# A two-layer recurrent block on one core: the feed-forward network moved into the first preparation, its gate into the first attention, and the regrouped copies of the second attention dropped

## The chip, the cores and the metric

The program runs on one core of one Trainium2 chip. The metric is the device time of one execution in microseconds, lower is better. Three runs of the kernel before gave a median of 1894.88 us (1894.84 to 1896.95). TensorE is called PE, VectorE DVE, ScalarE ACT, GpSimd POOL and SyncE SP, as in the profile.

## The reference, cut to what matters

The input x is 8 x 512 x 128 in float32. Two layers each add the product of an attention and a gate:

```
xn = layernorm(x)
s  = attention0(l2norm(xn) * gamma)          # 8 heads of 128, causal
g  = silu(ternary_ffn(xn))                   # 128 -> 512 -> 128, exact gelu between
x  = x + s * g
xn = layernorm(x)
s  = layernorm(attention1(xn) @ Wo + bo + xn)   # 16 heads of 8, key- and query-side relative positions
g  = silu(mixture_of_16_experts(xn))
x  = x + s * g
```

`_ternary_linear` divides its input by its root mean square (plus 1e-8) and multiplies by a weight rounded to -1, 0 or 1, with half of the mean absolute weight as threshold. The root mean square of the hidden 512 values is thus a factor per token that can be applied after the second product.

## The kernel before

All of x (`X`) and the sum of the layer (`S`) stay in SBUF, as 32 tiles of 128 tokens. Numbers are split into a float16 high and a float16 low part, and a product is made of the three (or two) products of parts. The program is a row of blocks with a barrier between them; in a block each engine has its own instruction stream, and semaphores order them.

1. `l0_prepare` (L163). Four rounds `c` of 8 tiles: statistics of `X` on DVE, normalised copy `XC` (L116), its own statistics for the norms, then `Z` (input of the attention) and `U` (input of the network), 16 small `tensor_scalar` a round (L265, L266). PE turns them (L311), ACT takes the high and DVE the low part. POOL makes the attention's weights (L214, L217).
2. `l0_attention` (L325). A slot for each of 64 pairs of batch and head (`all_slots`). PE goes first, ACT makes the exponentials (L435, L438), POOL the low parts (L395), DVE maxima and sums. `keep` (L398) copies the finished sum of a batch from `Sb` to `S` (L401).
3. `l0_ffn` (L622). Ternary weights, then 8 chunks of 512 tokens: `up` (L685, L687), Gelu twice (L722 high part, L723 float32), POOL `Hl` (L664), DVE squares and their sums (L760, L766), `down` (L697) and a product with ones for the sum of squares (L702). At the end 32 Silu (L730), the product with `S` (L780) and the sum with `X` (L670).
4. `l1_prepare` (L806). Normalised `XN`, turned; for each of 8 chunks the queries and keys (`project`) in high and low part `hs`, and the values. SP writes `hs` to `q_stack` and `k_stack`. A second, regrouped copy `hx` of each (L993 on DVE, L910 on POOL), where every fourth token stands together, goes to `q_groups` and `k_groups`. `XN` itself is kept in HBM (L888).
5. `l1_attention` (L1079). Four tiles `t` of 128 queries per batch, 16 slots `i` each. `first` (L1286) makes scores for 32 keys in one of four PSUM banks `A`; ACT and DVE split them into `S1H` and `S1L` (L1373, L1402), and a bank is free when L1402 has read it. `scores` (L1307) adds the query-side term and brings the keys to the partitions; then exponentials, POOL's low part (L1257) and `values`. `spread_k` (L1461, DVE) and `spread_q` (L1239, POOL) multiply the loaded rows `kc` and `qc` by the mask `gm` into `kd` and `qd`, four quarters a batch each: key quarters 0 to 2 of the next batch in its last tile (slots 5, 9 and 13), quarter 3 in slot 0 of the next. The loads are in SP's order, written by hand in `load` (L1197).
6. `l1_project` (L1492) and `l1_experts`, with `XN` read back (L1535).

The mask of `spread` before, whose innermost run is 4 elements:

```
n = src.shape[2]
return (dst.rearrange("p h (a j) -> p h a j", j=JG),
        src.unsqueeze(3).to_broadcast([P, H1, n, JG]),
        gm[:, :].unsqueeze(1).unsqueeze(1).to_broadcast([P, H1, n, JG]))
```

Of the kernel before, what the change touches and what calls it, by code (L numbers as in the profile page):

```python
# [57 lines left out]
def build(nc, ins, out):  # L58
    ctx = ExitStack()
    with ctx:  # L60
# [30 lines left out]

        qx_d = scratch("q_groups", (H1, D1, 4, BATCH, SEQ), F16)
        kx_d = scratch("k_groups", (H1, D1, 4, BATCH, SEQ), F16)
        xn_d = scratch("xn_keep", (TOK, DIM), F32)
# [3 lines left out]

        layer0(nc, sb, pb, sem, finished, ins, X, S, ident, ident_bf, ones_bf)
        layer1(nc, sb, pb, sem, ins, out, X, S, ident, ident_bf, ones_bf, (q_d, k_d, qx_d, kx_d, v_d, rb_d, ctx_d, xn_d))  # L100


# [41 lines left out]
def layer0(nc, sb, pb, sem, finished, ins, X, S, ident, ident_bf, ones_bf):  # L144
    with ExitStack() as st:
        ZH = sb("ZH", [P, TOK], F16, st)
        ZL = sb("ZL", [P, TOK], F16, st)
        UH = sb("UH", [P, TOK], F16, st)
        UL = sb("UL", [P, TOK], F16, st)
# [5 lines left out]
        wupT = sb("wupT", [P, FF], F32, st)  # L155
        wdnT = sb("wdnT", [P, FT, P], F32, st)
        l0_prepare(nc, sb, pb, sem, ins, X, S, ident, ident_bf, ones_bf,
                   ZH, ZL, UH, UL, MH, ML, NH, NL, cmask, wupT, wdnT)
        l0_attention(nc, sb, pb, sem, S, ident_bf, ones_bf, ZH, ZL, MH, ML, NH, NL, cmask)
        l0_ffn(nc, sb, pb, sem, finished, X, S, UH, UL, wupT, wdnT)  # L160


def l0_prepare(nc, sb, pb, sem, ins, X, S, ident, ident_bf, ones_bf,  # L163
               ZH, ZL, UH, UL, MH, ML, NH, NL, cmask, wupT, wdnT):

    with ExitStack() as st:
        XC = sb("XC", [P, TILES, DIM], F32, st)
        Z = sb("Z", [P, 2, CT, DIM], F32, st)
        U = sb("U", [P, 2, CT, DIM], F32, st)
        stats = sb("stats0", [P, TILES, 6], F32, st)  # L170
        statsn = sb("statsn", [P, TILES, 6], F32, st)
        mv = sb("mv0", [P, TILES, 2], F32, st)
        mvn = sb("mvn0", [P, TILES, 2], F32, st)
# [7 lines left out]
        woT = sb("woT", [P, H0, P], F32, st)  # L181
        cmf = sb("cmf", [P, 2, P], F32, st)
        eps = sb("eps0", [P, 1], F32, st)
        tp = [pb(f"tp{i}", [P, 512], F32, st) for i in range(4)]
        wp = [pb(f"wp{i}", [P, 512], F32, st) for i in range(2)]
        x_in = [sem(f"x_in{c}") for c in range(CH)]
        w_in, g_in, k_in = sem("w_in"), sem("g_in"), sem("k_in")
# [9 lines left out]
        with nc.Block() as block:  # L197
# [26 lines left out]
            def _(dve):  # L224
                step = Chain(dve, dve_step)
                nc.vector.memset(eps[:, :], 1e-5).then_inc(eps_ok, 1)
                nc.vector.memset(Z[:, :, :, 0:1], Z0)

                def lows(c):

                    for i in range(4):
# [1619 lines left out]
```

## Time and profile before

| what | us |
|---|---|
| median of 3 runs | 1894.88 |
| the profiled execution | 1901.74 |
| its span in the trace | 1900.0 |
| PE busy | 1608.2 (85%) |
| DVE busy | 1540.4 (81%) |
| ACT busy | 1260.4 (66%) |
| POOL busy | 1212.0 (64%) |

The span is that of one execution with the profiler on. Busy time is an average over stages with different limits, so the stages are read one by one: from the barrier that ends one to the barrier that ends the next, which engine is nearly always busy, and what the others wait for. Matmuls overlap, so the distance between the starts of two of them is their cost, and not the duration in their row.

### The profile page before, as it was taken

To read this page: it belongs to the slowest core of one execution; us is meant where nothing else is said; L and a number is where in the kernel's file an instruction comes from. 1 tells how busy PE (TensorE), PEld (TensorE's weight loads), DVE (VectorE), ACT (ScalarE), POOL (GpSimd) and SP (SyncE) were. 2 spreads that over 40 slices of the span, in tenths; PEclk is the share of its full clock that TensorE was granted. 3 is DMA by queue.
4 is the path that set the end of the run, shared out by engine and by line. 5 is a ranking of instruction groups with operands and counts; after the bars stand their busy time and mean duration, and the time that the engine had idled before them with its cause. 6 is when DMAs were issued, how large, how long until landed. Compare 5 with 4: busy or idle time off the path is not lost. (4 is left out here: it accounts for less than half of the span.)

```text
span 1900.0 us, 80769 instructions
## 1 busy us (share of the span) xinstructions
PE 1608.2 (85%) x34082; PEld 1330.8 (70%) x34082; DVE 1540.4 (81%) x2819; ACT 1260.4 (66%) x2475; POOL 1212.0 (64%) x932
## 2 busy tenths in 40 slices
PE   1599999999554249899898998989989899749996
PEld 1377777777342139799898998989989899744553
DVE  7777777777887488999989899999999999365556
ACT  1366666666454339788787887978878788625443
POOL 3054445545564127878787887878878788717843
PEclk9999999999776669999999999999999999969998
DMA  3000000000004930110011100111001100040001
GB/s 105 1 2 1 0 0 0 0 0 1 1 1 148 326 71 9 31 33 21 19 29 31 33 20 19 29 32 32 21 16 32 31 16 4 11 133 1 1 1 45
DMA packets 119582, 62.07 MB, mean 33 GB/s; under 512 B 58720, under 2 KB 116576, under 8 KB 119296
## 3 DMA queue, kind: packets, MB, share of 16 engines
q1 hardware_dynamic: 118064, 55.28, 10.6%
q8 instruction: 255, 4.18, 1.0%
q0 software_dynamic: 672, 2.10, 0.3%
q10 hardware_dynamic: 560, 0.26, 0.1%
q14 instruction: 31, 0.25, 0.0%
HBM read 32.06 MB, written 25.56 MB: 30 GB/s over the span
## 5 line engine op out<-in xcount | busy, mean ns | idle before, releaser
L1257 POOL TENSOR_TENSOR PL<-PF,PH 128x512 f16<-128x512 f32 x512 | 665.6, 1316 | 185.6 <-ACT PF L1383 184.9
L1381 ACT ACTIVATE PH<-B 128x512 f16<-128x512 f32 x512 | 305.7, 597 | 113.0 <-PE B L1327 113.0
L1402 DVE TENSOR_TENSOR S1L<-A,S1H 128x512 f16<-128x512 f32 x512 | 332.5, 680 | 52.8 <-ACT S1H L1373 52.7
L1373 ACT CAST S1H<-A 128x512 f16<-128x512 f32 x512 | 303.2, 592 | 89.6 <-PE A L1303 89.0
L1322 PEld LDWEIGHTS B<-qd,toep_bwd 128*128 128x128 f16 x8192 | 280.3, 96 | 62.8 <-issue 3.0
L395 POOL TENSOR_TENSOR PL<-PF,PH 128x384 f16<-128x384 f32 (+1 forms) x192 | 190.9, 995 | 202.0 <-ACT PF L438 198.0
L1327 PE MATMUL B<-idh,S1L 128*128 128x64 f16 x4096 | 310.2, 194 | 0.0
L1327 PE MATMUL B<-idh,S1H 128*128 128x64 f16 x4096 | 309.6, 193 | 0.2 <-issue 0.2
L1383 ACT ACTIVATE PF<-B 128x512 f32<-128x512 f32 x512 | 303.4, 593 | 0.7
L1409 DVE TENSOR_REDUCE mq<-S1H 128x16 f32<-128x2048 f16 x128 | 290.9, 2273 | 0.0
L1322 PE MATMUL B<-qd,toep_bwd 128*128 128x32 f16 x8192 | 285.6, 177 | 0.0
L1297 PE MATMUL A<-kbd,qst 128*128 128x128 f16 x2048 | 203.0, 223 | 92.8 <-DVE kd L1466 59.0
L1327 PEld LDWEIGHTS B<-idh,S1L 128*128 128x128 f16 x4096 | 260.6, 98 | 0.0
L1327 PEld LDWEIGHTS B<-idh,S1H 128*128 128x128 f16 x4096 | 258.4, 98 | 0.3 <-issue 0.3
L1303 PE MATMUL A<-kd,toep_fwd 128*128 128x64 f16 x4096 | 210.0, 194 | 0.0
L1317 PE MATMUL B<-dm,ones_bf 128*128 128x512 bf16 x512 | 195.5, 382 | 0.5 <-ACT PF L1383 0.4
L1297 PEld LDWEIGHTS A<-kbd,qst 128*128 128x128 f16 x2048 | 123.3, 99 | 97.6 <-issue 63.0
L1303 PEld LDWEIGHTS A<-kd,toep_fwd 128*128 128x128 f16 x4096 | 174.7, 99 | 0.0
L477 DVE TENSOR_REDUCE mx<-AXP 128x1 bf16<-128x512 f32 (+3 forms) x256 | 113.2, 486 | 31.2 <-PE AXP L550 31.0
L1341 PE MATMUL O<-S,PH 128*128 128x17 f16 x2048 | 135.3, 171 | 2.4 <-POOL PL L1257 2.4
L1343 PE MATMUL O<-S,PL 128*128 128x9 f16 x2048 | 133.3, 167 | 0.0
L1428 DVE TENSOR_TENSOR dm<-ident_bf,mx 128x1024 bf16<-128x1024 bf16 x64 | 126.8, 1981 | 2.3
(268 smaller groups left out, 4147.5 us busy)
## 6 DMA issues: line engine op xcount, KB each, us to landing
q_stack<-hs SPq DMA_DIRECT2D x16, 256.0 KB, 3.6
q_groups<-hx SPq DMA_DIRECT2D x16, 256.0 KB, 3.3
k_stack<-hs SPq DMA_DIRECT2D x16, 256.0 KB, 3.3
k_groups<-hx SPq DMA_DIRECT2D x16, 256.0 KB, 3.3
S<-k_groups SPq DMA_DIRECT2D x32, 128.0 KB, 2.8
qst<-q_stack SPq DMA_DIRECT2D x16, 256.0 KB, 3.0
kbd<-k_stack SPq DMA_DIRECT2D x64, 64.0 KB, 2.1
S<-q_groups SPq DMA_DIRECT2D x32, 128.0 KB, 2.8
```

Source lines behind the costliest of these rows:

```text
L395: nc.gpsimd.tensor_tensor(PL[:, h % NP, o0:o1], PF[:, h % 2, o0:o1], PH[:, h % NP, o0:o1], ALU.subtract).then_inc(p_low, 1)
L1257: nc.gpsimd.tensor_tensor(PL[:, g, r, :, o], PF[:, j % NP32], PH[:, g, r, :, o], ALU.subtract).then_inc(pl_ok, 1)
L1297: nc.tensor.matmul(bank[:, 4 * q:4 * q + 4, :], qst[:, q, t * P:(t + 1) * P], kbd[:, q, :, i * KC:(i + 1) * KC], start=(q == 0), stop=Fals ...
L1303: mm = nc.tensor.matmul(bank[:, :, a * JG:(a + 1) * JG], fwd[:, y:y + P], kd[:, :, r:r + JG], start=False, stop=(a == KC // JG - 1), skip_ ...
L1317: nc.tensor.matmul(bank[:, :], ones_bf[:, :], dm[:, g, :, half * QC:(half + 1) * QC], start=True, stop=False, skip_group_check=True)
L1322: nc.tensor.matmul(v[:, :, a * JG:(a + 1) * JG], bwd[:, y:y + P], qd[:, t % 2, g * HG:(g + 1) * HG, l:l + JG], start=False, stop=False, sk ...
L1327: mm = nc.tensor.matmul(v[:, h, :], part[:, t % 2, g * HG + h, r * P:(r + 1) * P], idh[:, half * QC:(half + 1) * QC], start=False, stop=(h ...
L1373: nc.scalar.copy(S1H[:, t % 2, :, i * KC:(i + 1) * KC], A[i % NA][:, :].rearrange("p (h c) -> p h c", h=H1)).then_inc(s1_hi, 1)
L1381: nc.scalar.activation(PH[:, g, r, :, half * QC:(half + 1) * QC], bank, ACT.Exp, scale=SM1)
L1383: nc.scalar.activation(PF[:, j % NP32], bank, ACT.Exp, scale=SM1).then_inc(p_ready, 1)
L1402: nc.vector.tensor_tensor(S1L[:, t % 2, :, o], A[i % NA][:, :].rearrange("p (h c) -> p h c", h=H1), S1H[:, t % 2, :, o], ALU.subtract).the ...
L1409: nc.vector.tensor_reduce(mq[:, q, :], S1H[:, t % 2, :, q * P:(q + 1) * P], AX.X, ALU.max)\
```

## The change

`l0_ffn` is gone. Its ternary weights are made on POOL at the start of `l0_prepare`, and its 8 chunks run there, together with the turning of `Z` and `U`, now also in 8 chunks of 4 tiles. The order on PE is `turned(c)`, `weights`, `up(c - 1)`, `down(c - 2)`. `XC` and its statistics are gone: the norms come from the variance of `X`, and `Z` and `U` are made from `X` in one operation with two scalars. The squares on DVE are replaced by Gram matrices on PE (`GR`, three matmuls beside each two of `DP`), whose diagonals DVE masks and adds up. `DP` and `GR` have one bank each. `S` starts as the network's output.

In `l0_attention` ACT takes the root `rr` at the start; DVE scales `S` by its reciprocal in the first four slots; ACT makes 4 Silu over 8 tiles each after slot 5 of the first batch; POOL waits for them in slot 6; `keep` multiplies `S` by `Sb` and adds it to `X`.

`l1_prepare` writes no `hx` and no `XN`. In `l1_attention` each of the four rows of partitions of `kc` (now two buffers of one quarter) and `qc` (one quarter) is loaded with all 128 tokens of the quarter from `k_stack` and `q_stack`, and the mask `gmk` has 128 elements in a row. `l1_project` makes `XN` anew on POOL.

```diff
+                def scaled(c):
+                    if c >= 2:
+                        dve.wait_ge(tp_ok, 2 * (c - 1))
+                    for i in range(KT):
+                        k = c * KT + i
+                        nc.vector.tensor_scalar(Z[:, c % 2, i, 1:DIM], X[:, k, 1:DIM], mv[:, k, 0:1], za[:, k:k + 1],
+                                                ALU.subtract, ALU.mult)
+                        u = nc.vector.tensor_scalar(U[:, c % 2, i], X[:, k, :], mv[:, k, 0:1], ub[:, k:k + 1],
+                                                    ALU.subtract, ALU.mult)
+                    u.then_inc(zu_ok, 1)
...
+                def keep(c):
+                    t = slice(c * KT, (c + 1) * KT)
+                    dve.wait_ge(dn_ok, c + 1)
+                    nc.vector.tensor_copy(S[:, t, :], DP[:, :].rearrange("p (t c) -> p t c", t=KT)).then_inc(y_ok, 1)
+                    step(nc.vector.tensor_tensor(diag[:, :, :], GR[:, :].rearrange("p (t c) -> p t c", t=KT),
+                                                 bc_mid(ident[:, :], KT), ALU.mult))
+                    nc.vector.tensor_reduce(ss[:, t], diag[:, :, :], AX.X, ALU.add).then_inc(y_ok, 1)
...
+                for c in range(1, NCK + 2):
+                    if c + 1 < NCK:
+                        scaled(c + 1)
+                    if 2 <= c < NCK:
+                        lows(c)
+                    if c <= 3:
+                        gammas(c - 1)
+                    if WP_AT <= c < WP_AT + 4:
+                        weights_low(c - WP_AT)
+                    if c >= 2:
+                        keep(c - 2)
...
+                def down(c):
+                    pe.wait_ge(hl_ok, (c + 1) * FT)
+                    if c >= 1:
+                        pe.wait_ge(y_ok, 2 * c)
+                    for k in range(KT):
+                        o = slice(k * P, (k + 1) * P)
+                        for f in range(FT):
+                            hh, hl = Hh[:, c % 2, f, o], Hl[:, c % 2, f, o]
+                            first, last = f == 0, f == FT - 1
+                            nc.tensor.matmul(DP[:, o], hh, td[:, f, :], start=first, stop=False)
+                            nc.tensor.matmul(GR[:, o], hh, hh, start=first, stop=False)
+                            nc.tensor.matmul(GR[:, o], hh, hl, start=False, stop=False)
+                            nc.tensor.matmul(DP[:, o], hl, td[:, f, :], start=False, stop=last)
+                            mm = nc.tensor.matmul(GR[:, o], hl, hh, start=False, stop=last)
+                    mm.then_inc(dn_ok, 1)
...
-                    nc.gpsimd.tensor_copy(S[:, bass.ds(b * LT, LT), :], Sb[:, :, :]).then_inc(s_kept, 1)
+                    t = bass.ds(b * LT, LT)
+                    nc.gpsimd.tensor_tensor(S[:, t, :], S[:, t, :], Sb[:, :, :], ALU.mult).then_inc(s_kept, 1)
+                    pool.wait_ge(s_kept, b + 1)
+                    nc.gpsimd.tensor_tensor(X[:, t, :], X[:, t, :], S[:, t, :], ALU.add)
...
+                    if isinstance(b, int) and b == 0 and h == GATE_AT + 1:
+                        pool.wait_ge(gate_ok, CH)
...
+                def gates():
+                    for c in range(CH):
+                        t = slice(c * CT, (c + 1) * CT)
+                        act.wait_ge(pre_ok, c + 1)
+                        nc.scalar.activation(S[:, t, :], S[:, t, :], ACT.Silu).then_inc(gate_ok, 1)
...
+                nc.scalar.activation(rr[:, :], ss[:, :], ACT.Sqrt, scale=1.0 / FF).then_inc(rms_ok, 1)
...
+                    nc.vector.tensor_tensor(S[:, t, :], S[:, t, :], bc_last(rr[:, t], P), ALU.mult).then_inc(pre_ok, 1)
...
-                        sp.wait_ge(hx_hi, n + 1)
-                        sp.wait_ge(hx_ok, n + 1)
-                        halves(dx[:, :, :, c, :], hx[:, n % 4], order, c, hx_out[n % 4])
-                    if c == NCK - 2:
-                        sp.wait_ge(xn_ok, CH)
-                        sp.dma_start(xn_d.rearrange("(t p) n -> p t n", p=P), XN[:, :, :]).then_inc(xn_out, 16)
...
-            n = src.shape[2]
-            return (dst.rearrange("p h (a j) -> p h a j", j=JG),
-                    src.unsqueeze(3).to_broadcast([P, H1, n, JG]),
-                    gm[:, :].unsqueeze(1).unsqueeze(1).to_broadcast([P, H1, n, JG]))
+            return dst, src, bc_mid(gmk[:, :], H1)
...
+                def key_rows(b, q):
+                    wait_for(sp, kd_ok, b * LT + q - 1)
+                    o = slice(q * P, (q + 1) * P)
                     for j in range(JG):
+                        sp.dma_start(kc[q % 2][32 * j:32 * j + 32], kg[b, :, :, o]).then_inc(kc_in[q % 2], 16)
+                def query_rows(b, t):
+                    wait_for(sp, qd_ok, b * LT + t)
+                    o = slice(t * P, (t + 1) * P)
                     for j in range(JG):
+                        sp.dma_start(qc[32 * j:32 * j + 32], qg[b, :, :, o]).then_inc(qc_in, 16)
...
+                def rest_of(b, following):
+                    query_rows(b, 1)
+                    value_rows(b, 0)
+                    query_rows(b, 2)
+                    value_rows(b, 1)
+                    if following:
+                        queries(b + 1, 0)
+                    query_rows(b, 3)
+                def load(b):
+                    if not (isinstance(b, int) and b == 0):
+                        key_rows(b, 0)
+                        key_rows(b, 1)
+                        rest_of(b - 1, True)
...
+                    query_rows(b, 0)
+                    key_rows(b, 2)
+                    if not (isinstance(b, int) and b == 0):
+                        keys(b, 0)
+                    key_rows(b, 3)
+                    keys(b, 1)
+                    queries(b, 1)
+                    bounds(b)
...
+                for t in range(TILES):
+                    i = nc.gpsimd.tensor_scalar(XN[:, t, :], X[:, t, :], mvx[:, t, 0:1], rstdx[:, t:t + 1],
+                                                ALU.subtract, ALU.mult)
```

## Rows read from the trace of the kernel before

**Rows 1.** Windows by stage: length, busy us of PE, PEld, DVE, ACT, POOL, PEclk, DMA, GB/s.

```profile
0.00:79.00 79.00, 18.89 (x96) 17.31 (x96) 62.73 (x274) 14.77 (x29) 16.47 (x10) 1.00 0.24 63
79.00:480.00 401.00, 393.04 (x4672) 295.69 (x4672) 303.76 (x896) 260.05 (x577) 195.31 (x201) 0.99 0.00 1
480.00:576.00 96.00, 51.01 (x386) 35.37 (x386) 79.79 (x89) 45.63 (x100) 61.44 (x42) 0.75 0.00 1
576.00:669.00 93.00, 30.70 (x208) 18.56 (x208) 57.69 (x170) 37.14 (x60) 20.79 (x19) 0.65 0.79 246
669.00:1656.00 987.00, 919.18 (x27136) 850.81 (x27136) 895.90 (x1056) 803.72 (x1537) 790.60 (x554) 0.97 0.10 25
1656.00:1708.00 52.00, 19.67 (x192) 18.88 (x193) 32.45 (x183) 10.06 (x15) 8.82 (x4) 0.60 0.44 128
```

**Rows 2.** Timeline (start us, us, engine line op): ends and starts of stages.

```profile
479.62 0.61 POOL L401 COPY S<-Sb 128x512 f32<-128x512 f32 x1 [3.52 <-DVE Sb L499]
...
669.45 0.90 SPq L1202 DMA_DIRECT2D S<-k_groups  x2
```

**Rows 3.** Timeline of the network's stage: the Gelu pairs and the matmuls of `down`.

```profile
487.44 0.60 ACT L722 ACTIVATE Hh<-UP 128x512 f16<-128x512 f32 x1 [5.61 <-PE UP L687]
...
488.41 0.61 ACT L722 ACTIVATE Hh<-UP 128x512 f16<-128x512 f32 x1
...
545.02 0.22 PE L697 MATMUL DP<-td,Hl 128*128 128x128 f16 x1
...
546.08 0.22 PE L697 MATMUL DP<-td,Hh 128*128 128x128 f16 x1
```

**Rows 4.** Timeline: eight float32 transposes in the first and in the second preparation.

```profile
20.72 1.97 PE L311 MATMUL tp<-ident,Z 128*128 128x128 f32 x8 [20.72 <-DMA wdnT<-in_w_downT]
...
603.13 1.07 PE L1037 MATMUL tq<-ident,XN 128*128 128x128 f32 x8
```

**Rows 5.** Timeline of the first preparation: DVE's normalisation without and beside POOL's operation.

```profile
9.77 2.14 DVE L116 TENSOR_SCALAR XC<-X,mv,rstd 128x128 f32<-128x128 f32 x8
...
25.67 5.31 POOL L217 TENSOR_TENSOR wqkv<-wgam 128x3072 f32<-128x3072 f32 x1
25.89 7.04 DVE L116 TENSOR_SCALAR XC<-X,mv,rstd 128x128 f32<-128x128 f32 x8
```

**Rows 6.** Groups of instructions and one timeline row: Silu over 8 tiles, a table load.

```profile
L1761 ACT ACTIVATE Y<-Y 128x1024 f32<-128x1024 f32 x4 | 4.0, 1046 | 0.2 <-DVE Y L1793 0.2
...
1713.54 1.28 ACT L1752 ACT_TABLE_LOAD   x1
```

**Rows 7.** Second preparation: DMA busy tenths in 40 slices of 576 to 669, then timeline.

```profile
DMA  2277100000399999999999999999999999999994
...
606.76 1.07 ACT L922 CAST XH<-tq 128x512 f16<-128x512 f32 x2
...
616.25 0.71 ACT L948 CAST vo<-vf 128x512 f16<-128x512 f32 x1 [1.28 <-DMA v_split<-vo]
...
645.88 2.27 DVE L1024 TENSOR_TENSOR tl<-tf,th 128x2040 f16<-128x2040 f32 x1
...
663.08 0.80 SPq L893 DMA_DIRECT2D rel_bound<-rb  x1
```

**Rows 8.** Windows (columns as in Rows 1): inside a batch and at its end.

```profile
750.00:780.00 30.00, 29.88 (x904) 27.69 (x900) 27.88 (x29) 26.64 (x52) 25.91 (x18) 1.00 0.13 31
780.00:810.00 30.00, 24.30 (x682) 21.95 (x679) 29.58 (x32) 20.27 (x38) 24.33 (x16) 0.94 0.08 21
```

**Rows 9.** L1466: durations ns min/median/max; then a float16 operation with one source.

```profile
L1466 DVE TENSOR_TENSOR kd<-S,gm x32: 2285/2968/5689, 673.9 to 1516.0; 128x2048 f16<-128x2048 f16 x32
...
648.19 0.48 DVE L1026 TENSOR_SCALAR toep_fwd<-th,side 128x1020 f16<-128x1020 f16 x1
```

**Rows 10.** Timeline of the projection: the wait for the re-read `XN`.

```profile
1680.70 4.42 DVE L1631 TENSOR_TENSOR XNb<-XNb,rows 128x4096 f32<-128x4096 f32 x1 [1.52 <-DMA XNb<-xn_keep]
```

**Rows 11.** DMA issues in the second attention: KB each, median us from issue to landing.

```profile
S<-k_groups SPq DMA_DIRECT2D x32, 128.0 KB, 2.8
```

More of the change, by code:

```diff
@@ L270, in _, with gammas, weights_low @@
+                def gammas(k):
+                    if k == 0:
+                        dve.wait_ge(g_in, 16)
+                        dve.wait_ge(w_in, 32)
+                    nc.vector.tensor_tensor(wgam[:, third(k), :], wqkv[:, third(k), :], bc_mid(gamma[:, :], H0),
+                                            ALU.mult).then_inc(wg_ok, 1)
+                def weights_low(n):
                     lo, hi = (ML, MH) if n < 2 else (NL, NH)
@@ new lines, in _ @@
+                nc.vector.tensor_scalar(nthr[:, :], thr[:, :], -1.0, None, ALU.mult).then_inc(thr_ok, 1)
+                scaled(0)
+                scaled(1)
+                dve.wait_ge(x_in[1], 16)
+                norm_stats(nc, step, X, stats, mv, 1).then_inc(var_ok, 1)
+                lows(0)
+                for c in range(2, CH):
+                    dve.wait_ge(x_in[c], 16)
+                    norm_stats(nc, step, X, stats, mv, c).then_inc(var_ok, 1)
+                lows(1)
+                scales(1)
@@ L298, in _ @@
                     act.wait_ge(wp_ok, n + 1)
[L299 removed]
+                    nc.scalar.mul(flat(hi[:, h:h + 4, :]), wp[:, :], QK_SCALE).then_inc(wp_hi, 1)
+                deviations(0)
+                highs(0)
+                highs(1)
+                deviations(1)
+                for c in range(1, NCK + 1):
+                    if 2 <= c < NCK:
+                        highs(c)
+                    if WP_AT <= c < WP_AT + 4:
+                        weights_high(c - WP_AT)
+                    gelus(c - 1)
@@ L318, in _, with weights @@
+                def weights(n):
+                    pe.wait_ge(w_in, 32)
+                    pe.wait_ge(wz_ok, 2 if n < 2 else 3)
+                    if n >= 1:
+                        pe.wait_ge(wp_lo, n)
                     for k in range(4):
@@ L359, in l0_attention @@
         acc_step, s_kept = sem("acc_step"), sem("s_kept")
+        rms_ok, rr_step, pre_ok, gate_ok = (sem(n) for n in ("rms_ok", "rr_step", "pre_ok", "gate0_ok"))
+        GATE_AT = 5
         def back(b, h, n):
@@ L1227, in _ @@
                 load(0)
-                with sp.Fori(1, BATCH) as b:
+                load(1)
+                with sp.Fori(2, BATCH) as b:
                     load(b)
+                rest_of(BATCH - 1, False)
             @block.gpsimd
```

549 lines of the change are left out of this document (223 added, 326 removed).

## The prediction, made before the changed kernel was run

> **What bounds the kernel now.** I read the stages one by one. The windows by stage [rows 1] show which engine is nearly always busy: in the first attention PE (393 of 401 us), in the second PE too, less fully (919 of 987). In the network's stage nothing is full: DVE 80 of 96 us, and PE only 51, at a mean clock of 0.75. In the second preparation every engine is below two thirds, but DMA is at 0.79, and the tenths of its slices [rows 7] stand at 9 for two thirds of the stage: its transfers bound it. In the first preparation DVE works 63 of 79 us and PE 19. Then I read inside the second attention [rows 8]: in the middle of a batch PE works 29.88 of 30 us and puts 904 matmuls through; at a batch's end it puts 682 through in the same time, and DVE is at 29.58 of 30. PE's gap there is DVE's work, and what DVE has there and nowhere else are the four mask products `kd`, 2.97 us each [rows 9].
>
> The sum is made against the profiled execution: 1901.7 us, span 1900.0.
>
> **A. The network's stage goes.** From the end of the last copy into `S` (479.62 + 0.61 [rows 2]) to the end of its window [rows 1]: 96 us. The last `keep` of the first attention, now a product and a sum, stays in front of the barrier. On POOL a tensor_tensor moves 3072 elements in 5.31 us [rows 5], 1.73 ns each, so 512 elements cost 0.9 and with its start about 1.1; two less the copy's 0.6 is +1.6, and with the semaphore between them 2. Net **-94**.
>
> **B. The first preparation grows.** Before, its first transposes start at 20.72 [rows 4]. Now three rounds must be filled ahead of a steady state: all eight scalings `za`, `ub` of a chunk, the ternary weights' thirds on POOL, and `gammas`; I place the third turn at about 33 us (20.7 plus two rounds of about 6). Then each of the remaining iterations costs:
> - PE, full clock: transposes 1.07 [rows 4]; `up`, 8 matmuls of 512 columns. Nineteen gaps of 128-column matmuls take 1.06 us [rows 3], 0.056 each, so 512 columns take 0.223 and eight 1.8, plus 0.6 where it waits for a Gelu pair (0.97 a pair [rows 3], four pairs 3.9); `down`, 80 matmuls, 4.5. Together about 7.8.
> - DVE: eight `scaled` operations 2.14 without POOL beside them [rows 5], but 7.04 beside POOL's one product of 5.31: the first stood still for as long as POOL's ran. POOL's operations are now about 1.1 long (`Hl`, 512 elements); two such waits make 4.3. `lows` about 1.4. `keep`: copy, product, reduction of 512 elements; the product at 4.42 us for 4096 [rows 10] is 0.55, three with their starts 1.9. Together 7.6, with `gammas` in three rounds 8.8.
> - ACT about 5, POOL about 6.
> I take 8.5 per iteration: 33 + 7 x 8.5 = 92.5, plus 2 for the product of weights, 4 for the clock's rise, and 9 for the end (`down`, 4.5, with `keep` of the chunk before and after it): 107.5 instead of 79. **+29**, between +20 (PE's 7.8 with nothing waiting) and +45.
>
> **C. The first attention** is full on PE [rows 1], so what lies in front of PE counts and what lies on POOL (195 of 401) or DVE (304 of 401) is mostly hidden. The root at its start needs a table, 1.28 us [rows 6], ahead of the first `project` on ACT; with DVE's scaling of 1024 elements (4.42 / 4 = 1.1 [rows 10]) in its first slot I take 2.5. After slot 5 ACT does 1.28 + 4 x 1.05 + 1.28 = 6.8 us [rows 6] for the gates. PE holds work from the slot ahead for about 1.5 and then waits: 5.3, and runs some microseconds at half clock after it, 1.7. DVE's four scalings lie beside PE. POOL's wait for `gate_ok` in slot 6 has the next heads' low parts queued behind it, and PE's scores wait for those; the gates are done by then, so it costs nothing, and if they are not, what it adds is their rest, already counted. **+10** (6 to 14).
>
> **D. The second preparation.** Without `hx` and `XN` a chunk sends 5 transfers for 9, and the bytes halve. Now DMA's part falls under ACT's. Two chunks take ACT from 606.76 to where it would have been ready at 616.25 - 1.28 = 614.97, with nothing else waited for; the cast of `vo` before which it waits 1.28 for a transfer [rows 7] then starts earlier. About 8.9 per pair and three more pairs: 633 to 634 for the last. After that the Toeplitz rows: from 645.88 to the end of the chain was 5.8 before, and from the issue of the last load, 663.08 [rows 7], to the second attention's first rows at 669.45 [rows 2], 6.4. 634 + 6.4 = 640 to 645 with the transfers' own ends. **-25** (-17 to -29).
>
> **E. The second attention.** The masks' innermost run becomes 128 elements instead of 4. What such a product costs in that form no row shows. Bounds: at the top no change, 2.285 us unblocked [rows 9]; at the bottom the only long float16 DVE operation that is fast, 1020 elements in 0.48 [rows 9], so 2048 in 0.96, with one source where `kd` has two. I take 1.2, nearer to the second, since that row shows float16 elements passing at over two per nanosecond when they lie packed, and both sources and the result are now packed. `kd`'s median is 0.69 above its minimum: it waits for POOL's products, and that stays: 1.9 instead of 2.97, 4.3 us less in each of the four products' windows. At a batch end PE loses 904 - 682 = 222 matmuls, 222 / 904 x 30 = 7.4 us; the clock of 0.94 is in that. DVE's 4.3 returns to PE, and with it part of the half-clock time, 1.3: 5.6 at each of 7 batch ends, **-39** (0 to -52, all of the loss).
>
> The Trainium skill ("VectorE: DVE Perf Modes", section "The perf-mode tier table (the rule you actually need)") gives 1224 ns for a 16-bit tensor_tensor of 2048 elements in SBUF at two per cycle and 2293 at one; the row of 2285 agrees with the second, and the first would leave the sum as it is.
>
> The loads are four times as many: 32 of them per batch for rows, 45 in all instead of 21. SP issues one in about 0.45 us (two in 0.90 [rows 2]): 20 us in a batch of about 120 (987 / 8), hidden; DMA is at 0.10 [rows 1]. A buffer comes free a tile ahead of its next use, and a load lands in 2.8 [rows 11]. The start of the stage and POOL's `qd` I leave unchanged.
>
> **F. The projection.** DVE waited 1.52 for the re-read `XN` [rows 10]. POOL now makes it, 32 operations of 0.3 to 0.45, 10 to 14 us in a stage where it is busy 8.8 of 52 [rows 1], before DVE needs it. **-1.5** (-2 to +3).
>
> **Sum:** -94 + 29 + 10 - 25 - 39 - 1.5 = -120.5. 1901.7 - 120.5 = 1781.2; times 1894.9 / 1901.7 for the median, **1775**.
>
> **The rivals.**
> 1. *`kd` is no faster.* For it: the median is set partly by POOL, and the price of the packed form is nowhere in the trace. Against it: the 0.48 row. E becomes 0: 1820.2, as a median 1814.
> 2. *The first preparation is slow.* (a) PE at half clock throughout. For it: eight transposes at 20.72 took 1.97 and later ones 1.07 [rows 4], and the network's stage had a mean of 0.75 [rows 1]. Against: PE now has 7.8 of 8.5 us of work. It would make an iteration 13.7 instead of 8.5: 8 x 5.2 = +42, a median of 1816. (b) DVE's eight small operations alternate with POOL's one by one, each waiting 1.1 for the one that POOL had started. As many as POOL has in that time, four or five: an iteration of 10, 7 x 1.5 = +10.5, a median of 1785. [rows 5] show the wait, though with one long POOL operation. The Trainium skill ("SBUF — State Buffer", section "Who interferes with whom") has this as a rule: the one that issues first holds the shared ports for its whole instruction, a fast-mode DVE operation or one with two inputs in SBUF then stands; the 7.04 against 2.14 agrees.
> 3. *The batch ends close wholly*, and B and D come out at their good ends: E -52, B +22, so -120.5 - 13 - 7 = -140.5, a median of 1755.
> 4. *Slower: the row loads come late.* One SP queue, in order, has 45 loads a batch, each behind those before it. If each had to land before the next moved, a load cost 0.45 [rows 2] + 2.8 [rows 11] = 3.25, 45 of them 146 us, and a batch would last that instead of (987 - 39) / 8 = 118.5: +27.8 x 8 = +222, a median of 1996. It begins to cost at 118.5 / 45 = 2.6 us a load, and makes the kernel slower than before from (118.5 + 120.5 / 8) / 45 = 2.97. Against it: at the start of the stage two loads are issued within 0.90, and 16 engines share 10% of load.
> 5. *The change doesn't do what it says*: DVE's gap at a batch end or the barrier of the removed stage is refilled by something else I haven't read.
>
> **How the numbers follow.** Forecast 55%, own range 1765 to 1788. Rival 1 15%, rival 2 15% (most of it (b)), rival 3 11%, rival 4 3%, rival 5 1%. Eight in ten reach from 1750 (rival 3) to 1816 (rivals 1 and 2a). A difference of 0.2% (3.8 us) is about what a measurement of this kernel can tell from none. All but rival 4 and part of rival 5 are faster by far more: faster 0.96, same 0.01, slower 0.03.
>
> **What the profile after would show.** No stage between the attentions' end and the second preparation. The first attention starts near 108; a steady PE pattern in the first preparation with a period of 8.5, of 10 if rival 2b holds, of 13.7 at clock 0.5 if 2a. One gap of about 5 us on PE beside the four Silu, and a late start of 2.5. The second preparation lasts about 68 us instead of 93, without tenths of 9 in DMA. `kd` with a minimum near 1.2 and a median near 1.9 (rival 1: 2.3 and more), and windows at the batch ends with 850 or more matmuls. No wait of DVE for `XN`. Waits of `kd` or POOL's `qd` for DMA would be rival 4. The prediction is most wrong if DVE at a batch end is bound by something other than `kd`'s own length, or if the chunks' loop in the first preparation has a chain (turn, low part, `up`, Gelu, `Hl`, `down`) that doesn't overlap.

## The result, and the profile after

The changed kernel took 1820.2 us (1819.1 to 1821.9), the kernel before 1895.9 beside it: a ratio of 0.960 (0.958 to 0.962), 76 us less. The forecast was 1775 with a range of 1750 to 1816. The profiled execution after is 1820.4 us, its span 1818.7, 81.3 us below that of before, where the sum had 120.5.

Read by stage, from one stage's first instruction to the next one's (my times from both traces, in us):

| stage | before | after | change | in the sum |
|---|---|---|---|---|
| first preparation, to ACT's first copy of the first attention | 80.2 | 106.3 | +26.1 | +29 |
| first attention, with the network's stage before | 496.2 | 415.9 | -80.3 | -84 (A and C) |
| second preparation | 93.1 | 64.3 | -28.7 | -25 |
| second attention | 990.9 | 986.4 | -4.5 | -39 |
| projection, to ACT's first copy of the experts | 48.3 | 54.4 | +6.1 | -1.5 |
| the rest | 191.4 | 191.4 | 0 | 0 |

The windows by stage of the kernel after (length, then busy us of PE, PEld, DVE, ACT, POOL, PEclk, DMA share, GB/s), to be held against [rows 1]:

```profile
0.00:104.00 104.00, 69.14 (x802) 55.31 (x802) 80.47 (x197) 46.47 (x90) 52.20 (x49) 0.95 0.16 49
104.00:522.00 418.00, 394.20 (x4672) 296.36 (x4672) 309.08 (x903) 269.80 (x585) 212.89 (x209) 0.99 0.00 0
522.00:586.00 64.00, 27.39 (x208) 18.09 (x208) 50.98 (x154) 36.80 (x60) 7.56 (x2) 0.71 0.63 194
586.00:1573.00 987.00, 917.72 (x27136) 851.11 (x27136) 888.47 (x1056) 802.17 (x1537) 773.36 (x556) 0.96 0.22 51
1573.00:1627.00 54.00, 18.95 (x196) 18.09 (x197) 33.44 (x182) 10.07 (x15) 33.77 (x35) 0.63 0.35 80
```

The second attention is nearly as long as before and PE is idle for 69 of its 987 us (68 before), though DVE's mask products became as cheap as I took them. The row of the key product, for [rows 9]:

```profile
L1488 DVE TENSOR_TENSOR kd<-S x32: 1212/2082/2826, 591.4 to 1426.2; 128x2048 f16<-128x2048 f16 x32
```

1.21 us unblocked (taken: 1.2) and 2.08 in the median (taken: 1.9). So the price was right and the place where it should have been saved was not. What stands there is in a row that I hadn't read. PE's loop over the batches ends in a branch back to its start, which the sequencer of PE executes (`PEldq`). The rows of this branch, first in the kernel before, then in the one after (durations min/median/max in ns):

```profile
L1364 PEldq COMPARE_BRANCH  x7: 83/4616/4867, 905.8 to 1623.4; - x7
```

```profile
L1387 PEldq COMPARE_BRANCH  x7: 83/3723/4047, 819.4 to 1536.1; - x7
```

Six of the seven are taken and last 4.6 us before and 3.7 after; the seventh isn't and lasts 0.08. The first branch comes at the end of the second batch. The end of the *first* batch has none, as the first batch stands ahead of the loop. Windows of 30 us at the ends of the first three batches (columns as in [rows 1]), before (the first of them is in [rows 8]) and after:

```profile
900.00:930.00 30.00, 24.23 (x669) 22.19 (x668) 29.58 (x33) 19.86 (x39) 21.69 (x14) 0.89 0.10 23
1020.00:1050.00 30.00, 24.27 (x678) 22.15 (x675) 29.58 (x33) 20.09 (x39) 22.53 (x15) 0.89 0.09 23
```

```profile
697.00:727.00 30.00, 25.52 (x754) 23.25 (x752) 29.58 (x33) 22.36 (x42) 23.76 (x17) 1.00 0.20 47
816.00:846.00 30.00, 24.64 (x689) 22.51 (x687) 27.26 (x30) 19.98 (x39) 20.38 (x14) 0.89 0.23 53
935.00:965.00 30.00, 24.57 (x692) 22.70 (x689) 28.33 (x33) 20.14 (x39) 19.65 (x15) 0.89 0.21 51
```

At the first end PE went from 682 to 754 matmuls, at full clock. At the others it went from 669 and 678 to 689 and 692, and DVE, at 29.58 of 30 before, is no longer full: it waits for ACT's `S1H` (2.4 us in 816 to 846), which waits for PE. The list of waits doesn't name the branch. PE's waits in 900 to 930 of before, then in 816 to 846 of after (us in total, times, longest):

```profile
PE A L1297 <- DVE kd L1466: 4.7, 1, 4.7
PE A L1297 <- DVE S1L L1402: 1.0, 1, 1.0
```

```profile
PE A L1320 <- DVE S1L L1425: 4.0, 1, 4.0
PE B L1345 <- issue: 1.3, 1, 1.3
```

The 4.7 us are put down to `kd` and the 4.0 to `S1L`, the last semaphore events ahead of the matmul. The key quarter that this matmul needs was made from 890.45 to 893.69, 17 us ahead of it, and the 4.0 us after is the branch of 4.05 that begins at 819.40.

### The profile page after: what moved, and what is told of

The parts are those of the page before. It is cut to its first block and busy times, and to the rows that moved or that the text cites. A ratio compares the mean times of both kernels' runs of the same rounds, so it can differ in the third digit from the quotient of the medians.

```text
span 1818.7 us, 81530 instructions
## 1 busy us (share of the span) xinstructions
PE 1602.5 (88%) x34402; PEld 1332.8 (73%) x34402; DVE 1470.5 (81%) x2643; ACT 1254.5 (69%) x2444; POOL 1198.3 (66%) x955
## 5 line engine op out<-in xcount | busy, mean ns | idle before, releaser
L1280 POOL TENSOR_TENSOR PL<-PF,PH 128x512 f16<-128x512 f32 x512 | 638.0, 1265 | 186.8 <-ACT PF L1406 186.6
L1432 DVE TENSOR_REDUCE S<-S1H 128x16 f32<-128x2048 f16 x128 | 290.8, 2272 | 0.0
L1451 DVE TENSOR_TENSOR dm<-ident_bf,mx 128x1024 bf16<-128x1024 bf16 x64 | 147.5, 2305 | 2.3
L1267 POOL TENSOR_TENSOR qd<-S 128x2048 f16<-128x2048 f16 x32 | 130.5, 4077 | 17.4 <-DMA S<-q_stack 17.4
```

The costliest lines, as they stand in the source:

```text
L1280: nc.gpsimd.tensor_tensor(PL[:, g, r, :, o], PF[:, j % NP32], PH[:, g, r, :, o], ALU.subtract).then_inc(pl_ok, 1)
L1432: nc.vector.tensor_reduce(mq[:, q, :], S1H[:, t % 2, :, q * P:(q + 1) * P], AX.X, ALU.max)\
```

## The experiments

The table has, for each kernel, its ratio to the kernel before, and how long the first batch of the second attention and the later ones (median of the second to the seventh) take in the trace. A batch is counted here from the end of its first exponential on ACT to the end of the next batch's first, so each of the seven holds one batch end. A slot in the middle of a batch takes 1.55 or 1.95 us by turns, 1.75 on average, in all of them, so 64 slots with no loss are 112, called the floor below.

| kernel | ratio (95%) | first batch | later ones |
|---|---|---|---|
| before | 1 | 119.2 | 119.7 |
| u_before | 1.002 (1.001 to 1.004) | 119.1 | 120.4 |
| cb_before | 0.999 (0.998 to 1.000) | 119.2 | 119.8 |
| after | 0.960 (0.958 to 0.962) | 116.3 | 119.4 |
| k4_after | 0.959 (0.957 to 0.961) | 115.6 | 119.6 |
| cb_after | 0.958 (0.956 to 0.959) | 113.1 | 119.5 |
| u_after | 0.954 (0.952 to 0.956) | 116.4 | 117.4 |
| k4_u_after | 0.950 (0.948 to 0.953) | 115.3 | 116.7 |
| k4_u_cb | 0.939 (0.937 to 0.941) | 112.7 | 113.5 |

**PE's loop written out.** The same edit in both kernels:

```diff
-                with pe.Fori(1, BATCH) as b:
+                for b in range(1, BATCH):
                     batch(b)
```

In the changed kernel (u_after):

> The changed kernel, but PE's loop over the batches of the second attention is written out (the same matmuls in the same order; only PE's seven passes of a loop become straight code). Theory (what PE loses at a batch's end is now mainly the branch back to the loop's start, 3.5 to 4.1 us each on PE in the trace, six of them, and the half clock after it): a batch goes from 119.3 to about 116.3 us, as the one boundary without a branch shows, so 6 x 3 = 18 us less, about 1802. Rival (DVE's kd and POOL's products set the stall, and the branch only lies beside it): under 3 us less, 1818 or more.

1810.5 us, ratio 0.954: about 10 us less, half of what was expected, and outside the rival's bound. The later batches took 117.4 instead of 119.4. The window of a later batch end now looks like the first one's, 754 matmuls at full clock:

```profile
818.00:848.00 30.00, 25.42 (x754) 23.35 (x751) 29.65 (x33) 21.95 (x42) 22.80 (x17) 1.00 0.25 59
```

In the kernel before (u_before):

> The kernel before with the same one edit. Theory: DVE's four kd keep PE waiting longer than the branch does, so writing the loop out gives nearly nothing: its one boundary without a branch took 119.2 us for 119.6 to 120.5 with one, so 3 to 5 us less, about 1892. Rival (the branch is an addend of its own in both kernels): 18 to 25 us less, about 1873.

1902.5 us: 4.5 us *slower*, where the theory had a little less time and the rival much less. The rival falls; the branch isn't an addend. With the branch a later batch end lost 7.7 us, and without it 8.4 (the first batch is 119.2 and 119.1), so taking the branch out brought nothing. Why it even cost 0.7 us a batch stays open.

**The mask in runs of 4.** Sources and loads stay those of the change (k4_after):

```diff
-            return dst, src, bc_mid(gmk[:, :], H1)
+            n = P // JG
+            return (dst.rearrange("p h (a j) -> p h a j", j=JG),
+                    src.rearrange("p h (a j) -> p h a j", j=JG),
+                    gm[:, :].unsqueeze(1).unsqueeze(1).to_broadcast([P, H1, n, JG]))
```

> The changed kernel, but kd and qd are multiplied by the mask in runs of 4 elements again (same sources, same loads). It prices the packed mask alone. Theory: kd goes back from 1.2 to 2.3 us at least (median near 3.0), but the time moves little, since the branch covers most of it: 3 to 8 us more, about 1825. Rival (my sum, 5.6 us at each of 7 batch ends): 39 us more, about 1859.

1819.8 us, no difference, and both theories were wrong about `kd`: it did not go back.

```profile
L1491 DVE TENSOR_TENSOR kd<-S,gm x32: 1212/2142/2517, 591.1 to 1425.6; 128x2048 f16<-128x2048 f16 x32
```

In the kernel before, the *source* was broadcast too (each loaded element read four times in a row); here only the mask is, in runs of 4, and the product is as fast as with the packed mask. So the source loaded in full, by four times as many loads, bought the speed, and the packed mask bought nothing. It even cost POOL something: `qd` took 3.60 us in the median before and in this kernel, and 4.08 with the packed mask.

Both edits (k4_u_after):

> Both edits: mask in runs of 4 and PE's loop written out. Theory: without the branch the shorter kd is worth more, so the distance between this kernel and the one with packed mask and written-out loop is larger than that with the loop: about 2.9 us at each of 7 batch ends, 20 us; this kernel at about 1822. Rival (the two don't cover each other): the distance is the same with and without the loop.

1804.5 us, below the 1822 of the theory, and 6 us below u_after rather than 20 above: since `kd` wasn't slower, this run could not show what a shorter `kd` is worth without the branch. What differs instead is POOL's 0.48 us per `qd`: a later batch is 0.7 us shorter by it without the branch, and not shorter with it.

**The division from PSUM.** At the first batch end of the kernel after, DVE waits for nobody (29.58 of 30 us busy); operations there that need 0.22 or 1.22 us when POOL is quiet last up to 3.4. This edit takes one of them out of POOL's way:

```diff
-                    nc.vector.tensor_tensor(ol[:, :, :], o[:, :, 0:D1], ol[:, :, :], ALU.add).then_inc(o_step, 1)
+                    nc.vector.tensor_tensor(o[:, :, 0:D1], o[:, :, 0:D1], ol[:, :, :], ALU.add).then_inc(o_step, 1)
...
-                    nc.vector.tensor_tensor(c, ol[:, :, :], bc_last(rz[:, :], D1), ALU.mult).then_inc(c_ready, 1)
+                    nc.vector.tensor_tensor(c, o[:, :, 0:D1], bc_last(rz[:, :], D1), ALU.mult).then_inc(c_ready, 1)
```

On top of k4_u_after (k4_u_cb):

> The changed kernel with the mask in runs of 4 and PE's loop written out (1804.5 in the runs before), and with the last division of the second attention reading its sum from PSUM instead of SBUF (the two operations of 64 elements a unit). Theory (at a batch end DVE, busy 39.4 of 39.8 us, spends 4.1 of it in two operations that take 0.23 each when POOL is idle: an operation with two sources in SBUF stands still while POOL's runs, one with a source in PSUM doesn't): the division's last operation is 0.25 everywhere and a batch is 1 to 3 us shorter, 7 to 20 us in all, about 1792. Rival (the length in the record isn't a wait for POOL, or PE is bound by something else): no change.

1781.0 us, 23.5 less than k4_u_after and more than the 7 to 20 expected; in the traces the second attention is 22.1 us shorter. The row of the division's last operation in k4_u_after, then in k4_u_cb:

```profile
L1471 DVE TENSOR_TENSOR cb<-S,rz x64: 224/610/2965, 654.8 to 1553.4; 128x64 f32<-128x64 f32 x64
```

```profile
L1471 DVE TENSOR_TENSOR cb<-O,rz x64: 224/225/227, 653.7 to 1530.0; 128x64 f32<-128x64 f32 x64
```

An operation of 0.22 us lasted up to 2.97 while both its sources lay in SBUF, and 0.227 at most with one of them in PSUM. In k4_u_after 52 of the 64 were longer than 0.3 us; each of these began while an operation of POOL ran and ended 0.08 us after that one's end, and none of the other 12 began beside one. So the length is a wait for POOL. A batch now takes 113.5 us, 1.5 over the floor. The Trainium skill ("SBUF — State Buffer", section "Who interferes with whom") has the rule that a VectorE instruction with two SBUF inputs contends with GpSimd's reads, and that one with a single SBUF input, outside the 2-port modes, does not; the two rows agree.

The same edit alone, with PE's loop left as it is, in the kernel after (cb_after):

> The changed kernel with one edit: the last division of the second attention reads its sum from PSUM. PE's loop stays. Theory (a batch end loses the longer of DVE's backlog and PE's branch with its half clock, not their sum): a batch goes from 119.4 to about 117.5, the first from 116.3 to 112.7, so about 15 us less, 1805. Rival (the two add up, so the edit is worth what it was with the loop written out, 3.2 us a batch and 3.6 in the first): 23 us less, 1797.

1817.4 us. Both were wrong: 3 us less, all in the first batch (113.1 instead of 116.3, as without the loop), and nothing in the six others (119.5). With u_after and k4_u_cb this fills the square, but for the mask, which is in runs of 4 in one cell:

| lost at a later batch end (batch less 112) | PE's loop | written out |
|---|---|---|
| division from SBUF | 7.4 | 5.4 (4.7 with runs of 4) |
| division from PSUM | 7.5 | 1.5 (with runs of 4) |

In the kernel after, a batch end costs the longer of two things, not their sum: DVE's backlog, or the branch with what follows it. Of the branch's 7.4 us, 3.5 to 4.1 are the branch, 1.3 to 2.4 a second gap of PE some 3 us later (the `issue` row above), and the rest goes with matmuls at half clock: the granted clock was 0.5 (1.2 GHz) for 6.8 us behind each of the six branches (mostly 10.2 in cb_after) and full at the first end, which has none. While PE stands, DVE and POOL can work their backlog off (DVE is 27.26 of 30 us busy there, 29.58 at the first end); so each hides the other.

And in the kernel before (cb_before):

> The kernel before with the same one edit. Theory (the loss at its batch ends that I put down to kd is in good part DVE standing still for POOL in operations with two sources in SBUF, the small division among them): 1.6 us a batch end in the record, and what comes after it, so 10 to 20 us less, about 1880. Rival (kd's own length is what counts, as in my sum): under 5 us.

1896.1 us, no difference that can be told (0.998 to 1.000), on the rival's side. The edit did what it does after: the division's last operation took up to 1.85 us in the kernel before and 0.23 at most here. At six ends the branch (4.6) could hide that, but the first batch, without a branch, stayed at 119.2 too. The median of `kd` rose from 2.97 to 3.13 us; whether the wait only moved there is not shown.

**Why the branch is long.** The first attention's loop has the same branch, and it takes 0.21 us. I lengthened its body, on PE alone: pairs of batches, then triples.

```diff
-                all_slots(pe, slot)
+                for h in range(H0 - 1):
+                    slot(0, h)
+                with pe.Fori(0, 3) as i:
+                    for k in range(2):
+                        slot(i * 2 + k, H0 - 1)
+                        for h in range(H0 - 1):
+                            slot(i * 2 + k + 1, h)
+                for b in range(6 + 1, BATCH):
+                    slot(b - 1, H0 - 1)
+                    for h in range(H0 - 1):
+                        slot(b, h)
+                slot(BATCH - 1, H0 - 1)
```

> The changed kernel, but in the first attention PE's loop goes over pairs of batches: three passes of 1168 matmuls instead of six of 584, which take a branch of 0.21 us each. Theory (the second attention's branch is 3.7 us because its body, 3392 matmuls, is long): the two taken branches are longer than 0.21, if the length where it begins to cost lies below 1168 matmuls; else they stay at 0.21. Rival (the length of the branch comes from something else in the second attention): 0.21. The total stays within 3 us of 1820.

> The same with two passes over three batches, 1752 matmuls in the body, one taken branch. Theory: clearly above 0.21 us, up to 4, and a gap on PE beside it. Rival: 0.21.

The taken branches were 3.39 and 3.58 us long in the pairs, 3.83 in the triples. PE's waits in the pairs, from 200 to 500 us (`issue` is time in which PE waited for no semaphore):

```profile
PE VP L729 <- issue: 5.9, 2, 3.0
PE VP L729 <- DVE V0L L625: 4.2, 5, 0.8
PE AXP L720 <- issue: 4.0, 2, 2.0
```

A batch with such a branch took 57.2 and 57.0 us there, the others 49.4: about 7.7 us each, as much as in the second attention (in the triples 56.6). The length of the body makes the difference, then, and the step lies between 584 matmuls (0.21) and 1168 (3.4). The totals, one run each, 1825.9 and 1816.6 beside 1899.5, are outside the 3 us that I had given for the pairs, and for a reason that belongs here: the second attention, whose code is untouched, became 10 us shorter in both. Its branches are as long as ever (3.5 to 4.5 us), but the second gap of 1.3 to 2.4 us behind each of them, the one put down to `issue`, is gone, the half clock is shorter (3.4 or 6.8 us), and a later batch takes 117.4 and 117.8 us instead of 119.4. That is what u_after has with no branch at all (117.4), as it should be if the longer of the two counts. In the second attention only the place of PE's code has moved. It has moved in sb_two (below) too, where the second gap is still there (1.3 to 2.0 us) and a later batch takes 119.6. Why the second gap comes and goes stays open.

The traces also show what goes on in such a branch. The DMA queues that carry instructions (packets, MB, share of 16 engines), from 206 to 502 us, in the kernel after, where five short branches are taken in that time, and in the pairs:

```profile
q14 instruction: 1, 0.01, 0.0%
```

```profile
q8 instruction: 33, 0.54, 0.8%
q14 instruction: 1, 0.01, 0.0%
```

Only PE's code differs between the two, so the 33 transfers of 16 KB on `q8` are PE's instructions. With 584 matmuls in the body none is fetched again in 296 us; with 1168 they are, all through the passes. And in each of the long branches of before, after and the pairs such a transfer begins 0.9 to 1.7 us after the branch's start and lasts 0.9 to 2.1. In the first branch of the pairs, from 255.1 to 258.4, it is all that DMA does:

```profile
q8 instruction: 1, 0.02, 1.9%
```

So PE waits in a long branch for instructions that it no longer holds. The transfer is a quarter to a half of the wait; what the rest is, no row says.

The Trainium skill ("Runtime: NRT & Kernel Launch", section "Instruction fetch mechanics") has a rule for this that I hadn't weighed: instructions are prefetched in sequence, and a taken branch to a target that is no longer held waits until a DMA has fetched it; for PE it gives an instruction memory of 2048 instructions. A matmul is two instructions here (a row of PE and one of PEld), so the bodies are 1168, 2336, 3504 and 6784 instructions and a few more. The one below 2048 took 0.21 us and the three above it 3.4 or more; the runs agree, and don't show a body nearer to the bound. The same section also speaks of a window of two blocks of 256 instructions; for PE the body of 1168 instructions at 0.21 us, with nothing fetched, doesn't agree with that.

**The rest of the sum.** Two buffers for `Sb` (sb_two); the loops over the batches of the first attention are written out on all engines for it:

```diff
-        Sb = sb("Sb", [P, LT, P], F32, st)
+        Sb = sb("Sb", [P, 2, LT, P], F32, st)
...
-                        wait_for(dve, s_kept, b)
+                        wait_for(dve, s_kept, b - 1)
```

> The changed kernel, but the first attention's running sum Sb has two buffers, batch by batch (its loops over the batches are written out on all engines, so that the parity is a constant). Theory (keep's product, 1.27 us on POOL where the copy took 0.61, holds the next batch's first accumulation on DVE, DVE's V0L comes late, and PE's batch is 49.44 instead of 48.78 us): a batch goes to 48.7 or a little under, so 7 x 0.7 to 0.9, 5 to 6 us less, about 1814.5. Rival (POOL's longer operations keep DVE out as such, whatever buffer they read): a batch stays at 49.4.

1813.8 us, ratio 0.957: 6.4 us less, for the 5 to 6 expected. A batch took 48.53 us, from product to product of `keep`, instead of 49.44. That is below the 48.77 of the kernel before as well: writing the loops out also took PE's branch of 0.21 us out of each batch, and the two parts weren't run apart. PE's wait is gone; in the kernel after it was, from 200 to 500 us:

```profile
PE VP L729 <- DVE V0L L625: 5.0, 6, 0.8
```

and the row of who waits for `keep`'s product names the chain:

```profile
L544 POOL TENSOR_TENSOR S<-S,Sb x8: 1262/1269/1269, 183.5 to 519.3; 128x512 f32 x7, 128x512 f32<-128x512 f32 x1
...
  DVE rz L647: 12.8, 7
```

The four Silu left out (no_gates; the sum is then multiplied by the gate's argument):

```diff
                         act.wait_ge(pre_ok, c + 1)
-                        nc.scalar.activation(S[:, t, :], S[:, t, :], ACT.Silu).then_inc(gate_ok, 1)
```

> The changed kernel without the four Silu of the first attention (left out: the gate's Silu, so the sum is multiplied by its argument). My sum has them at 7.0 us (5.3 of PE's wait, 1.7 of half clock). Theory: 5 to 7 us less, about 1814. Rival (the first batch's extra 10 us against before come from DVE's four scalings and the root): under 3 us.

1814.2 us: 6 us less. In the kernel after PE waited 4.1 us for ACT's `qH` behind the gates, and 3.4 us at half clock followed; both are gone. The timeline of ACT around the gates in the kernel after:

```profile
145.97 1.28 ACT L593 ACT_TABLE_LOAD   x1
147.26 3.89 ACT L593 ACTIVATE S<-S 128x1024 f32<-128x1024 f32 x4
151.06 0.57 ACT L575 ACTIVATE qH<-VP 1x512 f16<-1x512 f32 x1
```

One Gram product instead of three (no_gram):

```diff
-                            nc.tensor.matmul(GR[:, o], hh, hh, start=first, stop=False)
-                            nc.tensor.matmul(GR[:, o], hh, hl, start=False, stop=False)
-                            nc.tensor.matmul(DP[:, o], hl, td[:, f, :], start=False, stop=last)
-                            mm = nc.tensor.matmul(GR[:, o], hl, hh, start=False, stop=last)
+                            mm = nc.tensor.matmul(GR[:, o], hh, hh, start=first, stop=last)
+                            mm = nc.tensor.matmul(DP[:, o], hl, td[:, f, :], start=False, stop=last)
```

> The changed kernel with one of the three Gram products in the first preparation instead of three (left out: the low parts of the sum of squares). PE has 48 matmuls a chunk in down instead of 80, 1.8 us less. Theory (PE bounds the chunks from the fifth on, and in the three before them DVE does, which is 8.0 of 8 and 9.0 of 9 us busy): 5 x 1.8 = 9 us less, about 1811. Rival (PE bounds all of them): 14 us less. Rival (DVE or the chain from chunk to chunk does): under 4 us.

1812.2 us, 8 less; in the trace the first preparation is 5.8 us shorter, between the theory's 9 and the last rival's 4. PE waited 3.2 us for DVE's `ZL` there twice (0.6 and 1.4 in the kernel after), so with less work PE came to wait for DVE, and around the end of the second wait (62.2) its clock was at 0.5 for 6.8 us, which it isn't there in the kernel after. How the missing 3 us divide between the two is not shown. PE and DVE are nearly even there.

XN on two engines (xn_shared):

```diff
-                for t in range(TILES):
+                for t in range(XN_POOL):
                     i = nc.gpsimd.tensor_scalar(XN[:, t, :], X[:, t, :], mvx[:, t, 0:1], rstdx[:, t:t + 1],
...
+                for t in range(XN_POOL, TILES):
+                    i = nc.scalar.activation(XN[:, t, :], X[:, t, :], ACT.Identity, bias=nb[:, t:t + 1],
+                                             scale=rstdx[:, t:t + 1])
```

> The changed kernel, but in the projection POOL makes 12 of the 32 tiles of XN and ACT, which is idle there, the other 20. Theory (POOL's 32 operations of 0.79 us, 25.8 in all, hold DVE up for 7.0 us): that wait goes and the kernel is 6 to 7 us faster, about 1813. Rival (something else is late there, the expert weights' loads for one): under 2 us.

1817.5 us, 2.7 less, and 4.2 in the stage: neither the 6 to 7 nor the rival's under 2. The wait of 7.0 is gone, but ACT's 20 operations lay ahead of the exponential that the choice of experts waits for:

```profile
1577.05 7.81 ACT L1616 ACTIVATE XNb<-X,nb,rstdx 128x128 f32<-128x128 f32 x20
1584.76 0.63 ACT L1620 ACTIVATE L<-L 128x512 f32<-128x512 f32 x1
```

That exponential began at 1579.41 in the kernel after, whose stage starts 2.3 us earlier; so it came 3.1 us late.

**All of it together** (all_four): k4_u_cb, sb_two, and XN shared with ACT's part behind its second copy.

> What the runs point to, in one kernel: the change with the mask in runs of 4, PE's loop written out and the division from PSUM (1781 together), two buffers of Sb (6.4 us), and XN made by POOL (16 tiles) and, after its second copy of the projection, by ACT (16 tiles). If the parts add up: 1781 - 6.4 - 6 = about 1769.

1765.3 us (1764.9 to 1767.1), ratio 0.931 (0.929 to 0.933): 4 us below the sum of the parts and 55 below the changed kernel. The projection took 46.4 us. In three traces of kernels whose projection is that of before it took 48.4, 47.0 and 46.2, so this is no gain over before, but the loss is gone.

## Why the prediction was wrong

The sum missed by 39.2 us. Of that, 34.5 are term E; F brought 7.6, A and C together 3.7; B and D gave 2.9 and 3.7 back. E's term was 39 and the stage gave 4.5: 2.9 in the first batch, 2.5 in the six later ones together, and 1.0 lost at its start. The measured 1820 is just above rival 1's 1814 and the range's end.

- **E failed at "DVE's 4.3 returns to PE, ... 5.6 at each of 7 batch ends".** The price of `kd` and its remaining wait were right (1.21 and 2.08; DVE's four took 12.0 us of a batch end before and 7.8 after, 4.2 less where the forecast had 4.3). Two things took it. At six of the seven ends the place was held by PE's branch, which I hadn't looked for, because the end that I read in detail, 780 to 810 in [rows 8], was the only one without it. And even at that first end DVE gave only 2.9 us back instead of 5.6 (119.2 to 116.3), 754 matmuls in the window instead of the 850 or more of the forecast. What DVE did there instead were other operations with two sources in SBUF that stood still for POOL: the division from PSUM took 3.2 us more off this end. That these waits grew because `kd` became short is likely and not shown: in the kernel before the same edit moved the first batch by nothing. The reason in the forecast, that the saturated DVE is the cause, holds for the first end alone. The forecast named this as what would make it most wrong: DVE, or the batch end, bound by something other than `kd`'s own length. Rival 1, whose 1814 is nearest, names another mechanism and didn't come: `kd` is fast.
- **F failed in the price of one operation.** I took 0.3 to 0.45 us for a `tensor_scalar` of 128 elements on POOL; it took 0.79, 25.8 in all, and DVE waited 7.0 us for it. No row of the trace before had this form on POOL. The 1.73 ns per element of [rows 5] with the start of 0.2 that term B uses gives 0.42, inside what I took, so that rate doesn't carry over from a `tensor_tensor` to this form, and the range of F should have been wider for it.

```profile
1573.03 25.83 POOL L1568 TENSOR_SCALAR XNb<-X,mvx,rstdx 128x128 f32<-128x128 f32 x32 [3.12 <-POOLq L1174]
```

- **C was short by about 4 us.** The gates were nearly right (7.0 taken, 6 measured). "Mostly hidden" for POOL's work was the fault: `keep` has DVE's first accumulation queued behind its semaphore, so its product, 1.27 instead of the copy's 0.61, comes through in full, 0.66 a batch, 49.44 for 48.77.
- **B was right within 3 us.** The steady chunks lasted 8.5 us as taken, PE 8.1 of it busy at full clock; rival 2a didn't come. DVE's operations beside POOL's alternated as in rival 2b (1.20 us instead of 0.34), four of eight in two chunks and two of eight in the next two. In the first of them DVE was busy throughout and the chunk lasted 9.7 us, near rival 2b's 10; in the later ones PE's own work was as long. One chunk apart, DVE's copy of the product, in the kernel after:

```profile
70.95 0.69 DVE L293 COPY S<-DP 128x512 f32<-128x512 f32 x1 [0.93 <-PE GR L432]
...
79.48 0.69 DVE L293 COPY S<-DP 128x512 f32<-128x512 f32 x1 [0.81 <-PE GR L432]
```

- **D was right in its mechanism** and 3.7 us too careful: 64.3 us. DMA is still at 9 tenths in the second half of the stage (from 522 to 586):

```profile
DMA  1327951000000003999882999978999998999990
```

so "without tenths of 9" was wrong. But ACT, which had waited 10.3 us for `v_split` before, waits for no chunk's transfer now.
- **Rival 4 didn't come**: the row loads landed in 2.8 us as before, and after the start of the stage (up to 612 us) no product waited for one.

## What to carry to other kernels

When a loop repeats, read its ends one by one: the first pass of this one was outside the loop, and the only end without the branch was the one I took for all seven. A gap of PE with a plausible semaphore next to it isn't explained until that event is shown to come last by its own time; look in the engine's sequencer rows for a branch, count the instructions in the loop's body, and see whether the instruction queue moves anything during its passes. Where DVE is saturated beside a busy POOL, count the time that its operations with two SBUF sources stand still before counting the operations themselves: moving one source of a 0.22 us operation to PSUM was worth 22 us here, but only once PE's loop was written out (3 us with it), and nothing in the kernel before.

## What the runs showed of the hardware that I had not expected

- A taken branch of PE took 0.21 us with 584 matmuls in the loop's body, 3.4 to 3.6 with 1168, 3.8 with 1752 and 3.4 to 4.9 with 3392 (not taken: 0.08). The first fetches nothing; in the long ones looked at (before, after, pairs) PE's instruction queue moves 16 KB. With the half clock and a second gap behind it, a batch is 7.2 to 7.7 us longer in the first attention; in the second a batch end with it costs 5.4 to 7.7 over the floor, the less where the second gap is missing. The branches of the other engines in the same loops took 0.04 to 0.08.
- A float16 product on DVE, 2048 elements with both sources in SBUF, took 2.29 us at least with a source in which each element is read four times in a row, and 1.21 with a packed source, whether the mask came in runs of 4 or of 128. On POOL the mask in runs of 128 was the slower: 4.08 for 3.60.
- A `tensor_scalar` with two per-partition scalars, 128 elements in float32, took 0.79 us on POOL, 0.39 as an activation on ACT (7.81 for 20), and 0.34 on DVE in the first preparation.
